# An attention-and-experts kernel on eight cores: the passage from attention to the experts reordered, low parts moved to one engine, and a softmax through tanh

## What was changed

The low parts are all made by DVE, and the high parts by POOL for the first eight items and then one in eight, by ACT otherwise. The ring of buffers for the gated parts is turned by six, and only from item 6 on (IN_G) does a high part wait for the last output projection. The first half's norm, logits and routing begin a unit earlier; Gelu's table is fetched right after the first half's Exp, and the first two Gelus follow in the attention's tail. The second half's residual addition, squares and norm stand behind the first gated products, the first half's four residual steps on POOL stand between the items, and the second half's softmax is exp(x) = ((1 + t) / (1 - t))^2 with t = tanh(x / 4), for which DVE gets four small steps. The core of the diff:

```diff
-LAST_PAIR, POST_Z, POST_ROUTER = OUT_AT + 1, UNITS, UNITS + 1
+LAST_PAIR, POST_Z, POST_ROUTER = OUT_AT + 1, UNITS - 1, UNITS
...
-ROUTE_Z, ROUTE_LOGITS, ROUTE_GT = 3, 6, 20
-ROUTE_LOW, ROUTE_GT_OUT = 8, 25
-ROUTE_STEPS = {11 + i: i for i in range(3)}
-ROUTE_STEPS.update({15 + i: 3 + i for i in range(9)})
-ROUTE_EXP_AFTER = 17
+ROUTE_ATTENDED, ROUTE_SQUARES, ROUTE_MEAN = 1, 5, 3
+ROUTE_Z, ROUTE_LOGITS, ROUTE_GT = 5, 8, 23
+ROUTE_LOW, ROUTE_GT_OUT = 10, 28
+ROUTE_STEPS = {12 + i: i for i in range(3)}
+ROUTE_POWERS = {15 + i: i for i in range(4)}
+ROUTE_STEPS.update({18 + i: 3 + i for i in range(9)})
+ROUTE_TANH_AFTER = 17
+EARLY = 8
+IN_G, IN_TAIL = 6, 2
+FIRST_RESIDUAL_AFTER = {3 + 2 * i: i for i in range(4)}
+SPREAD_FIRST = 6
...
-        high_by_act = lambda e: e % 4 != 3
-        low_by_pool = lambda e: e > 3 and e % 3 == 1
+        high_by_act = lambda e: e >= EARLY and e % 8 != 7
...
-                for i in range(4):
-                    residual(layer, 0, i)
...
             def experts(layer):
-                pool.wait_ge(o_acc.sem, o_acc.at(layer, CB))
+                pool.wait_ge(pt.sem, pt.at(layer, UNITS))
                 for e in range(ALL_ITEMS):
+                    if e == IN_G:
+                        pool.wait_ge(o_acc.sem, o_acc.at(layer, CB))
                     if not high_by_act(e):
                         high_part(layer, e)
-                    if e == ROUTE_Z - 2:
+                    if e in FIRST_RESIDUAL_AFTER:
+                        residual(layer, 0, FIRST_RESIDUAL_AFTER[e])
...
-                    if e >= HIGH_LAG:
-                        low_part(layer, e - HIGH_LAG)
...
+            def fetch_gelu():
+
+                act.activation(unused[:, :], half_neg[:, 0:1], ACT.Gelu)
...
+            def router_tanh(layer):
+                w = slots_of[1]
+                act.wait_ge(lg_sub.sem, lg_sub.at(layer, 2))
+                act.activation(ex[:, w, :], lg[:, w, :], ACT.Tanh, scale=0.25).then_inc(lg_exp.sem, 1)
...
                     if u == UNITS + 1:
-                        router_exp(layer, 0)
+                        router_exp(layer)
+                        fetch_gelu()
+                        probabilities_out(layer, UNITS - 1)
...
+                    if u == POST_Z:
+                        high_part(layer, 1, 0, col("g2"))
+                        probabilities_out(layer, UNITS - LAG)
...
+                    if u == UNITS + 2:
+                        for e in range(IN_TAIL):
+                            hidden(layer, e)
...
             def experts(layer):
-                for e in range(ALL_ITEMS):
+                for e in range(IN_TAIL, ALL_ITEMS):
                     hidden(layer, e)
                     if e >= HIGH_LAG:
                         hidden_high(layer, e - HIGH_LAG)
-                    if e == 2:
+                    if e == ROUTE_SQUARES:
                         squares(layer, 1)
                     if e == ROUTE_Z + AHEAD:
                         high_part(layer, 1, 1, col("g2"))
-                    if e == ROUTE_EXP_AFTER:
-                        router_exp(layer, 1)
+                    if e == ROUTE_TANH_AFTER:
+                        router_tanh(layer)
...
+                    if u == POST_Z:
+                        pe.wait_ge(p_exp.sem, p_exp.at(layer, UNITS - 1))
+                        transposed(layer, 1, 0)
+                    if u == POST_ROUTER:
+                        if layer == FFN0:
+                            for wait in last_lows(SMALL_WEIGHTS):
+                                pe.wait_ge(*wait)
+                        router(layer, 0)
+                    if u == POST_ROUTER + 1:
+                        expert_in(layer, 0)
+                    if u == POST_ROUTER + 2:
+                        if layer == FFN0:
+                            for wait in last_lows(REW1):
+                                pe.wait_ge(*wait)
+                        pe.wait_ge(lg_sub.sem, lg_sub.at(layer, 1))
+                        expert_in(layer, 1)
                 context(layer, UNITS - 1)
-                if layer == FFN0:
-                    for wait in last_lows(SMALL_WEIGHTS + STREAM):
-                        pe.wait_ge(*wait)
-                expert_in(layer, 0)
-                pe.wait_ge(lg_sub.sem, lg_sub.at(layer, 1))
-                expert_in(layer, 1)
+                gates_transposed(layer, 0)
+                expert_in(layer, 2)
                 pe.wait_ge(c_out.sem, c_out.at(layer, UNITS - 1))
                 output(layer, 1, HP - 2, HP - 1)
-                expert_in(layer, 2)
-                gates_transposed(layer, 0)
+                spread(layer, 1)
+                spread(layer, 2)
                 pe.wait_ge(c_out.sem, c_out.at(layer, UNITS))
                 output(layer, 1, HP - 1, HP)
                 expert_in(layer, 3)
-                spread(layer, 1)
-                spread(layer, 2)
                 for e in range(4, AHEAD):
                     expert_in(layer, e)
+                    if e - 1 < SPREAD_FIRST:
+                        spread(layer, e - 1)
...
                     if u == LAST_PAIR + 1:
                         mean_square(layer, 0)
-                    if u == UNITS - 1:
                         attended_normed(layer, 0)
+                    if u == POST_Z:
+                        low_part(layer, 1, 0, col("g2"))
...
+            def power_step(layer, i):
+
+                e_, d = ex[:, slots_of[1], :], lg[:, slots_of[1], :]
+                if i == 0:
+                    dve.wait_ge(lg_exp.sem, lg_exp.at(layer, 2))
+                    dve.tensor_scalar(d, e_, -1.0, 1.0, ALU.mult, ALU.add).then_inc(pw_step.sem, 1)
+                else:
+                    dve.wait_ge(pw_step.sem, pw_step.at(layer, i))
+                    if i == 1:
+                        dve.reciprocal(d, d).then_inc(pw_step.sem, 1)
+                    elif i == 2:
+                        dve.scalar_tensor_tensor(out=e_, in0=e_, scalar=1.0, in1=d, op0=ALU.add, op1=ALU.mult)\
+                            .then_inc(pw_step.sem, 1)
+                    else:
+                        dve.tensor_tensor(e_, e_, e_, ALU.mult).then_inc(pw_step.sem, 1)
...
-                low_part(layer, 1, 0, col("g2"))
                 for i in range(12):
                     route_step(layer, 0, i)
                 gates_out(layer, 0)
-                attended(layer, 1)
...
             def experts(layer):
@@ -1577,16 +1615,19 @@
                     if e % ITEMS:
                         gated_by(layer, e)
                     while low_next <= (e - low_lag(e) if e < ALL_ITEMS - 1 else e):
-                        if not low_by_pool(low_next):
-                            gated_low(layer, low_next)
+                        gated_low(layer, low_next)
                         low_next += 1
 
-                    if e == 0:
+                    if e == ROUTE_ATTENDED:
+                        attended(layer, 1)
+                    if e == ROUTE_MEAN:
                         mean_square(layer, 1)
-                    if e == ROUTE_Z - 1:
+                    if e == ROUTE_Z:
                         attended_normed(layer, 1)
                     if e == ROUTE_LOW:
                         low_part(layer, 1, 1, col("g2"))
+                    if e in ROUTE_POWERS:
+                        power_step(layer, ROUTE_POWERS[e])
```

More of the change, by code:

```diff
@@ L253, in build @@
         hsb = [V[:, k // 4, (k % 4) * SEQ:(k % 4 + 1) * SEQ] for k in range(NH)]
-        gated_hi = [gated[:, 2 * k, :] for k in range(PAIRS)]
-        gated_lo = [gated[:, 2 * k + 1, :] for k in range(PAIRS)]
+        in_ring = lambda e: (e - IN_G) % PAIRS
+        gated_hi = lambda e: gated[:, 2 * in_ring(e), :]
+        gated_lo = lambda e: gated[:, 2 * in_ring(e) + 1, :]
         yT = e_tile[5]
@@ L383, in build @@
         rt_step = signal("rt_step", 12 * CB)
+        pw_step = signal("pw_step", 4)
         g_ready, gT_acc, gT_out = signal("g_ready", CB), signal("gT_acc", CB), signal("gT_out", CB)
@@ L388, in build @@
         hi_out, hi_out_act = signal("hi_out", highs[0]), signal("hi_out_act", highs[1])
-        lows = [sum(low_by_pool(e) == by for e in range(ALL_ITEMS)) for by in (False, True)]
-        lo_out, lo_out_pool = signal("lo_out", lows[0]), signal("lo_out_pool", lows[1])
+        lo_out = signal("lo_out", ALL_ITEMS)
         ex_out = signal("ex_out", ALL_ITEMS - CB)
@@ L406, in low_done @@
         def low_done(layer, e):
-            by = low_by_pool(e)
-            signal_ = lo_out_pool if by else lo_out
-            return signal_.sem, signal_.at(layer, sum(low_by_pool(n) == by for n in range(e + 1)))
+            return lo_out.sem, lo_out.at(layer, e + 1)
         halves = lambda ap: ap.rearrange("p (k i) -> p k i", k=2)
@@ L582, in attention @@
                 for u in range(UNITS + 1):
+                    if u == LAST_PAIR + 1:
+                        rsqrt(layer, 1, 0)
                     if u >= 1:
@@ L597, in attention @@
```

(94 more changed lines are left out.)

## The program it belongs to

```python
x = x + 0.5 * ffn(layernorm(x)); x = x + retention(layernorm(x)); x = x + 0.5 * ffn(layernorm(x))
# ffn, per token; 16 heads of 64, causal over the sequence's 256 tokens
attn_out = softmax_attention(rmsnorm(x)) @ o_w + o_b + xn
an       = rmsnorm(attn_out)
shared   = gelu(an @ sh_w1 + sh_b1) @ sh_w2 + sh_b2
aff      = softmax(an @ router_w + router_b)          # 31 experts
gates    = top 3 of aff, the rest 0
h        = gelu(an @ re_w1[e] + re_b1[e])             # all 31 experts
routed   = sum over e of gates[e] * h[e] @ re_w2[e], and gates @ re_b2
return shared + routed + an + attn_out
```

## Baseline

| | before |
|---|---|
| time, median of 3 | 360.91 us (360.1 to 361.0) |
| the profiled execution | 361.4 us |
| its span, slowest core | 359.4 us |
| spans of the 8 cores | 357.5 to 359.4 us |
| PE / DVE / ACT / POOL busy | 91% / 79% / 74% / 62% |
| chain that ended last: PE / DVE / ACT / POOL | 43% / 21% / 13% / 12% |

### Its profile

The page is one execution under the profiler, slowest core; times in us unless marked ns, Lnnn a source line. Parts: engine busy times, 40 slices in busy tenths (PEclk is TensorE's granted clock), DMA queues, the critical chain, the costliest instruction groups (busy, mean ns, idle before and its releaser), DMA issues.

```text
span 359.4 us, 7733 instructions; the slowest of 8 cores (357.5 to 359.4 us)
## 1 busy us (share of the span) xinstructions
PE 328.2 (91%) x2656; PEld 283.9 (79%) x2656; DVE 282.9 (79%) x771; ACT 265.8 (74%) x738; POOL 222.7 (62%) x318
## 2 busy tenths in 40 slices
PE   8767989799899999999998988999999999899995
PEld 8546767688788898987887887677878787899994
DVE  3898989958467999997699559699985547697885
ACT  3767988869678998673476576598995877888882
POOL 2346899999616776563257654479999633355442
PEclk9989899999999999999999999699999999999999
DMA  6920661012600000000000000000000000000000
GB/s 145 229 88 20 185 207 31 0 32 83 177 0 0 3 3 0 2 2 1 2 2 0 3 0 0 2 1 2 2 1 3 2 0 2 0 4 3 15 2 15
DMA packets 8918, 11.37 MB, mean 32 GB/s; under 512 B 1456, under 2 KB 6448, under 8 KB 8752
## 3 DMA queue, kind: packets, MB, share of 16 engines
q1 hardware_dynamic: 8880, 10.88, 11.1%
HBM read 10.62 MB, written 0.26 MB: 30 GB/s over the span
## 4 chain that ended last, share of the span: by engine, by line
PE 43%; DVE 21%; ACT 13%; POOL 12%; issue 6%; DMA 2%; SPq 1%; POOLq 0%; DVEq 0%; ACTq 0%
POOL G L590 6%; PE scores L928 6%; PE bank L928 5%; PE transposes L1137 4%; PE transposes L928 4%; PE bank L959 4%; POOL E L549 4%; PE bank L1137 3%; PE scores L989 3%; PE scores L1128 3%; DVE V L1567 3%; PE transposes L1003 3%; DVE gated L1571 2%; PE bank L1016 2%; ACT V L796 2%
## 5 line engine op out<-in xcount | busy, mean ns | idle before, releaser
L590 POOL TENSOR_SCALAR G<-G,rinv 128x128 f32<-128x128 f32 (+1 forms) x128 | 67.6, 545 | 2.8 <-DVE rinv L1466 2.8
L549 POOL TENSOR_TENSOR E<-E 128x512 f32<-128x512 f32 x34 | 44.4, 1306 | 30.6 <-DVE E L1459 20.6
L740 ACT ACTIVATE G<-scores,negm 128x128 f32<-128x128 f32 (+1 forms) x128 | 52.2, 423 | 13.9 <-DVE negm L1472 13.8
L1567 DVE TENSOR_TENSOR V<-V,scores 128x256 f32<-128x256 f32 x124 | 50.3, 414 | 11.0 <-PE scores L1128 8.9
L1571 DVE TENSOR_TENSOR gated<-V,gated 128x256 fp32r<-128x256 f32 x88 | 49.9, 571 | 0.3 <-ACT gated L811 0.3
L796 ACT ACTIVATE V<-scores,c_cols 128x256 f32<-128x256 f32 x86 | 40.2, 474 | 9.4 <-PE scores L928 7.7
L612 POOL TENSOR_SCALAR gated<-V 128x256 fp32r<-128x256 f32 x32 | 15.8, 494 | 50.3 <-DVE V L1567 50.2
L811 ACT ACTIVATE gated<-V 128x256 fp32r<-128x256 f32 x96 | 39.5, 413 | 8.3 <-DVE V L1567 8.1
L1128 PE MATMUL scores<-gates,sel 128*128 128x256 f32 x124 | 35.7, 295 | 3.2 <-DVE V L1567 2.8
L989 PE MATMUL scores<-E 64*128 64x128 f32 x384 | 31.5, 299 | 2.5 <-POOL E L549 2.5
L1137 PE MATMUL transposes<-gated,hi_rew 128*128 128x256 f32 x124 | 33.1, 288 | 0.8 <-POOL gated L617 0.8
(11 more groups left out here) (312 smaller groups left out, 1043.9 us busy)
## 6 DMA issues: line engine op xcount, KB each, us to landing
C<-in_rew SPq DMA_DIRECT2D x8, 256.0 KB, 5.6
E<-in_rew SPq DMA_DIRECT2D x4, 256.0 KB, 2.8
c_decay<-in_decay SPq DMA_DIRECT2D x1, 1024.0 KB, 7.8
G<-in_wv SPq DMA_DIRECT2D x2, 256.0 KB, 6.1
c_ow<-in_ow SPq DMA_DIRECT2D x1, 512.0 KB, 5.3
c_rwo<-in_rwo SPq DMA_DIRECT2D x1, 512.0 KB, 9.3
N<-in_rew SPq DMA_DIRECT2D x2, 256.0 KB, 2.7
E<-in_rwv SPq DMA_DIRECT2D x2, 256.0 KB, 5.4
```

What stands on the lines that cost most here:

```text
L549: pool.tensor_tensor(dst, dst, swapped, ALU.add).then_inc(qk_rot.sem, 1)
L590: last = pool.tensor_scalar(w, w, rinv[:, n % NPB, q, h:h + 1], 1.0, ALU.mult, ALU.mult)
L740: last = act.activation(prob[:, u % NPB, h, a:b], S[u % 2][:, h, a:b], ACT.Exp, bias=negm[:, u % 2, q, h:h + 1], accum_out=rsum[:, u % NPB ...
L1567: dve.tensor_tensor(hsb[e % NH], hsb[e % NH], gate_ps(e), ALU.mult).then_inc(hg_out.sem, 1)
```

## Measured

New time over old: 0.9922, so faster.

The changed kernel takes 358.02 us (median of 4) against 360.96 us for the kernel before, timed beside it: ratio 0.9922, 95% interval 0.9901 to 0.9943, so 2.9 us less. The profiled execution took 357.6 us, its slowest core 355.8 us. One of the four executions (365.5 us) was a slow one, with two cores of one die at a granted TensorE clock of 0.91; the ratio is of the others.

What follows compares the result with a forecast made beforehand. PE was taken as the bound in the experts' steady stretch, with gains only where it starves. Passage 2 x 1.5 plus softmax 2 x 1.5 minus 1.5 us for DVE in FFN0 gave 4.5 us: 356.4 us, range 351.5 to 361.5 us.

Steps and rivals of the forecast that it cites:

- the bound: Experts' steady stretch: PE bounds it, 87 matmuls in 10 us with no idle time, work the change does not make smaller.
- The passage, 1.5 us per block: Passage into the experts: Gelu's table fetched earlier and routing brought forward, so PE starves less; 1.5 us won per block.
- Tanh for Exp, 1.5 us per block: Second half's softmax: if Tanh shares Gelu's table, two loads go and most of 1.8 us returns; 1.5 us per block.
- The 16 missing matmuls of the stretch before: Stretch from 312 us: 54 matmuls in 8 us against 70 at the steady rate, 1.8 us lost around Exp's table loads.
- The low parts on DVE, nearly a wash at 0.42 us each: DVE, each block: 64 low parts at 0.42 us take 26.9 us against 25.1 us for 44 at 0.571 us.
- 1.5 us off in FFN0 for the new DVE work: Late FFN0, where DVE is busy for all of 8 us: the added DVE work costs 1.5 us.
- the 3.0 us counted: FFN0: passage and tanh gains, 1.5 us each, before the 1.5 us taken off for DVE.
- The forecast for FFN1, 3.0 us: FFN1: passage and tanh win 1.5 us each, with nothing taken off for DVE.
- The way to slower: DVE's low parts stay near 0.57 us, 11 us more per block; about 364.5 us; slower given 0.17.
- the 8 us feared: FFN0, short of DVE time: could pass on 8 of the 11 us more that slow low parts take.

## Review

### Why the prediction was right, and where it was not

The forecast was 356.4 us, 4.5 us less; measured were 358.0 us and 2.9 us less. The direction held, and so did the bound (PE at 87 matmuls in 10 us in FFN1's steady stretch, before and after). The main cause of the outcome: the gain is FFN1's block, 64.63 to 61.67 us, and FFN0's, short of DVE time, gave all of its own back, 69.98 to 70.44 us (a block is timed from the end of the attention's last transposes to its last matmul out of an expert, median of eight cores). Three parts make FFN1's 2.96 us, each measured by adding it to the kernel with those named ahead of it: all low parts on DVE 0.86 us, the passage with the high parts placed anew 1.24 us, tanh 0.86 us. The same three steps in FFN0 are +1.32, -0.79 and -0.07 us, together +0.46 us.

- *The passage, 1.5 us per block.* About right at the place it spoke of: the first matmul out comes 1.4 us sooner in FFN0 and 1.2 us in FFN1, and the table load is out of the chain. But it was counted as if nothing behind it could undo it. With the low parts shared with POOL again and Exp put back, the first matmul out came just as early, and the kernel took 361.9 us, more than before: FFN0 was 1.0 us longer than before. In FFN1 of the kernel with only the low parts shared again, POOL, which the change gives the early high parts and the residual's steps, stands in the chain of waits ahead of PE; there on three cores, and on half the cores with Exp put back too, TensorE's granted clock then fell. The passage pays in both blocks only with the low parts off POOL.
- *Tanh for Exp, 1.5 us per block.* The mechanism was right, the size was not. Both table loads of 1.28 us in the middle of each block are gone (ten loads in the trace before, six after). With Exp put back alone the kernel took 358.8 us, and the term is worth 0.86 us in FFN1 and 0.07 us in FFN0. The 16 missing matmuls of the stretch before were read as the loads' doing alone, though four steps of DVE come in exchange and FFN0, short of DVE time, hardly gains. The Trainium skill, "ScalarE: Activation LUTs", section "What ACT_TABLE_LOAD costs", gives 1283 ns for a load and 1380 ns for the drain with it, by which two switches would be 5.3 us, an estimate from that page; the trace agrees on the load, 1.28 us, but shows no drain beside it: before the change the load for Exp in FFN0 starts at 114.90 us, 0.01 us after the instruction ahead of it ends, and Exp 0.02 us after the load. What the block paid, 0.86 us, was less than the two loads' 2.6 us, for PE had other matmuls meanwhile: it was busy for 6.86 of the 8 us from 312 us, where the second load of FFN1 stands.
- *The low parts on DVE, nearly a wash at 0.42 us each.* This step failed. The sum took the mean of both blocks, 25.1 us for 44 low parts, and 26.9 us for 64, so 1.8 us more per block. In FFN1 one took 0.439 us, near the forecast, but 64 took 27.8 us where 44 had taken 23.2, 4.6 us more, for which DVE had room there. In FFN0 they took 33.5 us, 0.529 us each, where 44 had taken 26.7 us, 6.8 us more: POOL's own low parts were gone, but its subtractions for the retention's weights and its rotations were not, and a low part that starts beside one of them ends 0.28 us after it. With those subtractions replaced by instructions of 0.62 us (which leaves the low parts of the retention's weights out) the kernel took 355.7 us and FFN0 68.3 us; the same edit in the kernel before won 1.2 us there, so 1.2 of these 2.2 us were paid before the change too.
- *1.5 us off in FFN0 for the new DVE work.* Close as a size: all low parts on DVE in the kernel before, alone, lengthened FFN0 by 1.3 us. But the forecast kept the gains of passage and tanh on top, and in a block that DVE bounds, those were mostly not paid out, 0.86 of the 3.0 us counted: FFN0 was to win 1.5 us and lost 0.46.
- *Missed altogether:* the low parts off POOL shorten FFN1 by 0.86 us, 0.57 us of it at the end, where PE waited for POOL's low part of the third last item. The forecast for FFN1, 3.0 us, so came out right by luck: passage and tanh gave 2.1 us of it, and a term that the forecast did not have gave the rest.
- *The way to slower,* low parts staying near 0.57 us: half of it came true, in FFN0 (0.529 us), and cost less than the 8 us feared.

What stays open: why TensorE's clock fell on some cores and not on others in the two changed kernels with low parts on POOL, though the eight cores had run within 0.02 us of each other up to item 9 of FFN1; and how FFN0's lead would have fared with POOL's subtractions moved elsewhere and not shortened, which no run tried. That it is the shorter time and not the one input that relieved DVE is seen in the traces: low parts end 0.27 us after POOL's instructions of one input as well.

### What to carry to other kernels

Price a moved instruction by what runs beside it at its new place, stage by stage: the same low part took 0.44 us in FFN1 and 0.53 us in FFN0. Where two like stages have different limits, sum them apart, for a lead won early in the stage that another engine bounds is spent before its end (2.0 us here). And the parts of a change need not add up: the passage alone cost time here (361.9 us against 360.7 us before), the low parts alone bought none (361.5 against 360.8), and the two together won (358.8 against 360.7).

### What the runs showed of the hardware

A two-input DVE instruction with both inputs in SBUF, 0.42 us alone, ended 0.26 to 0.29 us after the POOL instruction of 128x256 elements or more, with one input or two, that had started before it, and so took up to 1.42 us (144 of the 146 on the changed kernel's eight cores that had over 0.16 us of POOL's instruction still to come; in the other two POOL's took 0.85 us in place of 0.51). Beside a POOL instruction of 128x2 elements and 0.71 us 24 of them kept 0.42 to 0.43 us, as did a multiplication with an input in PSUM beside any of them. Gelu, Tanh and Gelu again on ACT ran with no table load between them: from the routing to the end of a block the changed kernel's trace has one load, where there were three. And PE at 35 matmuls in 6 us was followed, on some cores only, by 3.4 us at a granted clock of 0.53.
